# SP's first loads in another order: four transfers of chunks 0 to 2 ahead of the first swap

### What is the reference?

```python
hidden = x
for i, (w, b) in enumerate(zip(weights, biases)):        # two layers of 128
    z = einsum('bhd,bfd->bhfd', hidden, x).reshape(B, hidden.shape[1] * F, D)
    y = relu(einsum('bcd,oc->bod', z, w) + b[None, :, None])
    if i != n_layers - 1:
        hidden, direct = y[:, :64, :], y[:, 64:, :]
    else:
        direct = y
    finals.append(direct)
return concatenate(finals, axis=1).sum(-1)
```

### What does the change do?

Four transfers move ahead of `swap(0)` in SP's list: the row of chunk 2, the last quarter of w2, the first block of squares and the first pair of turns of chunk 2. The second pair of turns of chunk 2 now comes right behind the swap, ahead of two pairs of chunk 1. What is transferred is the same.

```diff
             load_rot(0, 2)
             load_rot(0, 3)
             load_w2(2)
+            load_row(2)
+            load_w2(3)
+            load_x_sq(0)
+            load_rot(2, 0)
             swap(0)
-            load_x_sq(0)
-            load_w2(3)
+            load_rot(2, 1)
             for g in range(2, GROUPS):
                 load_rot(1, g)
-            load_row(2)
-            for g in range(GROUPS):
+            for g in range(2, GROUPS):
                 load_rot(2, g)
             for step in STEPS:
```

### What did one profiled run look like?

How to read it: one execution, slowest core, us unless ns; L and a number is a source line. 1 busy time by engine, 2 the same in 40 slices (tenths; PEclk the granted TensorE clock), 3 DMA queues, 4 the chain that set the end, 5 groups by cost and what they waited for, 6 DMA issues and landing times.

```text
span 272.9 us, 3357 instructions; the slowest of 8 cores (267.9 to 272.9 us)
## 1 busy us (share of the span) xinstructions
PE 251.6 (92%) x902; PEld 171.6 (63%) x902; DVE 226.4 (83%) x210; ACT 230.9 (85%) x496; POOL 225.1 (82%) x105
## 2 busy tenths in 40 slices
PE   8539489899999989999999999999999999999994
PEld 2214257577676767777577767676676767686672
DVE  0649539989897979999998998988998998899771
ACT  2558197998989799999989898989989898997971
POOL 1315169998997998989999989898889989997990
PEclk9876979999999999999999999999999999999999
DMA  5997998474755829176656648293827356201000
GB/s 122 311 283 129 302 322 262 153 235 188 190 217 127 288 47 340 38 177 269 193 217 162 254 111 302 49 326 100 275 109 219 150 141 235 67 0 39 11 0 10
DMA packets 18292, 47.57 MB, mean 174 GB/s; under 512 B 3200, under 2 KB 3424, under 8 KB 18272
## 3 DMA queue, kind: packets, MB, share of 16 engines
q1 hardware_dynamic: 18272, 47.35, 56.5%
HBM read 40.29 MB, written 0.10 MB: 148 GB/s over the span
## 4 chain that ended last, share of the span: by engine, by line
PE 38%; ACT 29%; issue 13%; DMA 8%; DVE 7%; SPq 3%; POOL 1%; ACTq 1%; DVEq 0%
PE y L413 19%; ACT zh L471 14%; PE y L424 10%; PE y L403 9%; DVE z L687 5%; ACT top L523 4%; DMA raw_w<-w 4%; ACT direct L503 4%; DMA x_row<-x_rows 4%; ACT hidden L494 3%; ACT hidden_ps L490 2%; ACT row_ps L539 1%; SPq L291 1%; DVE z_ps L687 1%; POOL zl L278 1%
## 5 line engine op out<-in xcount | busy, mean ns | idle before, releaser
L278 POOL TENSOR_TENSOR zl<-z,zh 128x1024 fp32r<-128x1024 f32 x89 | 210.8, 2402 | 22.1 <-ACT zh L471 22.0
L471 ACT ACTIVATE zh<-z 128x1024 fp32r<-128x1024 f32 x89 | 94.7, 1070 | 9.9 <-DVE z L687 9.3
L413 PE MATMUL y<-zh,w2h 128*128 128x512 f32 x184 | 83.9, 456 | 8.7 <-ACT zh L471 8.7
L413 PE MATMUL y<-zh,w2l 128*128 128x512 f32 x184 | 72.6, 395 | 0.0
L403 PE MATMUL y<-z,raw_w 128*128 128x512 f32 x144 | 67.9, 593 | 0.0
L687 DVE TENSOR_TENSOR z<-swapped_ps,x_rot 128x1024 f32<-128x1024 f32 x57 | 67.0, 1211 | 0.5 <-PE y L403 0.5
L687 DVE TENSOR_TENSOR z<-hidden_ps,x_rot 128x1024 f32<-128x1024 f32 x53 | 62.4, 1213 | 0.0
L278 DVE TENSOR_TENSOR zl<-z_ps,zh 128x1024 fp32r<-128x1024 f32 x31 | 37.8, 1219 | 22.0 <-ACT zh L471 21.8
L424 PE MATMUL y<-zl,w2h 128*128 128x512 f32 x184 | 55.9, 402 | 0.0
L413 PEld LDWEIGHTS y<-zh,w2h 128*128 128x128 f32 x184 | 34.8, 189 | 26.4 <-issue 11.3
L413 PEld LDWEIGHTS y<-zh,w2l 128*128 128x128 f32 x184 | 34.9, 190 | 12.2 <-issue 6.0
(11 more groups left out here) (37 smaller groups left out, 180.9 us busy)
## 6 DMA issues: line engine op xcount, KB each, us to landing
x_rot<-x_rots SPq DMA_DIRECT2D x64, 512.0 KB, 6.5
x_row<-x_rows SPq DMA_DIRECT2D x16, 256.0 KB, 7.5
swapped<-hidden SPq DMA_DIRECT2D x32, 64.0 KB, 2.1
swapped<-hidden SPq DMA_DIRECT2D x16, 128.0 KB, 2.4
sq_parts<-sq_high SPq DMA_DIRECT2D x28, 64.0 KB, 4.8
raw_w<-w SPq DMA_DIRECT2D x4, 256.0 KB, 11.5
sq_parts<-sq_low SPq DMA_DIRECT2D x14, 64.0 KB, 5.0
x_sq<-x_own SPq DMA_DIRECT2D x3, 256.0 KB, 5.8
```

Source lines behind the costliest of these rows:

```text
L278: eng.tensor_tensor(zl[:, slot(step), :], from_z, zh[:, slot(step), :].bitcast(F32), ALU.subtract).then_inc(s_low[step.kind], 1)
L413: mm = pe.matmul(y, w[:, step.k * PAIR + j, :], zh[:, slot(step), j * C:(j + 1) * C], start=step.first() and j == 0 and w is wh, stop=Fals ...
L471: act.activation(zh[:, slot(step), :], from_z, ACT.Copy).then_inc(s_high, 1)
```

### What were the times without the change?

| what | before |
|---|---|
| time, median of 3 runs | 272.29 us (272.0 to 272.94) |
| span of the profiled execution, slowest core (7) | 272.9 us |
| spans of the 8 cores | 267.9 to 272.9 us |
| busy share of PE / ACT / DVE / POOL | 92% / 85% / 83% / 82% |
| granted TensorE clock, 0 to 15, 15 to 34, 34 to 48.1 us, then | 0.89, 0.82, 0.88, 1.00 |
| data moved on the transfer queue, share of 16 engines | 47.35 MB, 56.5% |
| ACT's longest wait for x_row up to 45 us, cores 0, 3, 6 | 4.3, 5.0, 4.6 us |
| the same on core 7, up to 60 us | 7.2 us |

### Faster or slower?

The edit saved 0.82% of the run time.

| what | before | after |
|---|---|---|
| time, median of 14 runs each | 273.61 us (272.0 to 275.72) | 271.39 us (271.15 to 271.89) |
| ratio | | 0.9918, 95% interval 0.9893 to 0.9942 |
| slowest core of the profiled execution | core 7, 272.9 us | core 5, 269.9 us |
| spans of the 8 cores | 267.9 to 272.9 us | 267.6 to 269.9 us |
| copy of chunk 2's row starts, 8 cores | 28.4 to 33.4 us, median 30.7 | 28.1 to 30.5 us, median 28.6 |

The account below looks back on a forecast made before the run. Round 0's start bounds the kernel, through ScalarE's wait for chunk 2's row: 7.2 - 2 = 5.2 us gained on the slowest core, about 4 on others, so about 4.3 us less, 268.0 us; 8 times in 10 between 264.8 and 271.4.

Parts of the forecast that it names:

- the start bounds, and the rounds keep what it gains: Round 0's start, not the steady rounds, bounds the kernel; the rounds keep most of the gain, about 4.3 us.
- the row lands near 23 us and the wait for it goes: Chunk 2's row, issued at about 9 us, lands near 23 us; ScalarE's 7.20 us wait on the slowest core goes.
- 1.31 MB ahead of the swap cost 4.4 us: On SP's queue at 300 GB/s: swap lands near 27 us instead of by 25.00 us, its copy waits 2 us.
- The sum for the core that was slowest: In round 0 on the slowest core: 7.2 us row wait less 2 us swap wait, 5.2 us gained.
- On the others 4.3 to 5.0 less some swap delay, about 4: In round 0 on the other cores: row wait of 4.3 to 5.0 us less some swap delay, about 4 us gained.
- The prediction's strongest case for a slower kernel: At 110 GB/s the 1.31 MB take 12 us, swap lands at 34 us, kernel about 274 us; slower: chance 0.09.

Follow-up runs that it names:

- the last two runs: Changed kernel again, 271.39 us, 0.9895 of before; and changed kernel with only chunk 2's row ahead of the first swap, again, 271.64 us, 0.9892 of before.
- the two runs on one chip: Changed kernel with one more pair of turns ahead of the swap, 285.33 us, 0.999 of before; and with the row behind the swap, 281.96 us, 0.987.

### Why the prediction gave twice the gain

The prediction said 4.3 us less, 268.0 us; the kernel got 2.2 us faster, to 271.39 us, which is 0.9918 of before (0.9893 to 0.9942). The way was right, the size was not. Of the 3.4 us between 268.0 and 271.39 us, 2.1 us are gain that did not come; the other 1.3 us are the median that it started from (272.29 us in three runs, 273.61 us in 14).

In round 0 ScalarE copies first the swapped tile, which a small transfer of 0.26 MB (the swap) brings, and two entries later the row of chunk 2.

- **That the start bounds, and the rounds keep what it gains: right.** From the copy of chunk 2's row to a core's end it is 239.3 to 239.6 us on all eight cores before, and on seven of eight after.
- **That the row lands near 23 us and the wait for it goes: right.** Issued at 9.7 us, it had landed by 22.8 us on cores 5 and 7. The wait was 4.3 to 7.7 us over the eight cores and is none now. (The rates that it summed to 4.92 MB at 22.5 us come to 5.21 MB; 0.26 MB of them are the swap.)
- **That 1.31 MB ahead of the swap cost 4.4 us, so that it lands near 27 us: nearly right.** Its longest transfer took 8.5 us in the median, against 4.0 us before. Its copy starts at 27.0 to 29.4 us, in the median at 27.6 us.
- **The sum for the core that was slowest: nearly right.** It was 7.2 us less 2 us. That core waits 2.9 us for the swap and copies the row 4.8 us sooner (33.35 to 28.56 us), and its span fell from 272.9 to 268.2 us.
- **"On the others 4.3 to 5.0 less some swap delay, about 4": this step failed.** The swap delay that it set at 1 us or less measured 2.6 to 5.3 us. ScalarE is ready for the swapped tile at 22 to 26 us, and the copy of it starts at 27 us or later on every core, also on those whose row had been copied at 28 to 30 us. With the swap at its own 27 us, the row could not be copied before 28.1 us on any core; where it had been copied at 28.39 us, 0.3 us was all there was to gain, and 0.3 us came. Over the seven others the row's copy moved by 0.0 to 3.7 us, on three of them by 0.3 to 0.75 us and on one by nothing. That one, with the row copied at 30.47 us before and 30.45 us now, ends at 269.9 us in both kernels and is the slowest of the eight in the profile after. The 4.3 to 5.0 us had been read from three cores whose row came early, while on the other five the wait was 5.0 to 7.7 us.

The kernel's time is that of its slowest core, and which one that is changes from run to run: in 14 runs of the changed kernel, seven different cores. So a core's two profiles are not a fair pair: on the core that gained nothing, `hidden`, which the swap waits for, came at 19.0 us after and 17.4 us before. The spread is a sounder measure. On the chip of the last two runs the slowest core spanned 271.0 to 273.5 us in seven runs of before and 269.5 to 269.8 us in four of the changed kernel, the fastest 266.6 to 267.5 and 267.5 to 268.1 us: in the median the slowest core gained 2.8 us, and the fastest nothing.

The main cause of the measured outcome is that one wait was traded for another that stands behind nearly as long a queue of loads. The last transfer that round 0 needs used to be the row, with 2.10 MB from the swap, the first of the transfers in question, to its own end; now it is the swap, with 1.57 MB from the row, now the first, to its end. The 0.52 MB between the two are the gain: the row's copy moved by 2.0 us in the median (30.7 to 28.6 us). Three runs show it; the first two ran on a chip with a lower granted clock, where no interval is to be had. With one more pair of turns (a load of 0.52 MB) ahead of the swap (2.10 MB again) the copy fell back to a median of 31.0 us and the time to 0.999 of before. With the row put behind the swap and the other three loads ahead (1.57 MB) the copy came at a median of 28.2 us and the time was 0.987 of before, so the early issue of the row, on which the prediction's sum stood, was not needed. With the row alone ahead (0.52 MB) the first swap was hardly waited for and the copy came at 24.9 us, 4.2 us sooner than in the changed kernel on the same chip; but the time was the same, 271.64 against 271.39 us, since the second swap then stood behind the loads that had been put off and was waited for by 1.5 to 4.8 us. The loads are a debt that some transfer pays.

The prediction's strongest case for a slower kernel, a swap that lands only at 34 us, did not come: the rates of 70 to 209 GB/s in the trace before were not what the moved bytes ran at. Between the runs with 2.10 and 1.57 MB ahead, 0.52 MB cost 2.0 us (before against changed) and 2.7 us (the two runs on one chip), so 190 to 260 GB/s (an estimate).

### What carries over to other kernels?

Moving a load ahead of a small copy that others wait for takes its bytes from one wait and puts them on the next: count the bytes ahead of each transfer that ends a wait, old and new, and price the difference, not the wait that goes away. Do it for every core; where the cores end apart, the gain is that of whichever is slowest afterwards. Putting less ahead of the first such copy is worth only as much as the next copy behind the same loads leaves of it.

### What did the runs show of the hardware?

A small transfer between two tiles of on-chip memory (0.26 MB in three parts of 64 and 128 KB), whose parts land 2.1 and 2.4 us after their issue in the median of the whole kernel, took 7.3 to 10.0 us at the longest part behind 1.31 MB of loads already issued, and 6.4 to 9.7 us when ScalarE issued it on a queue of its own: in this kernel the second queue gave it no way around the loads.
